# First graph layer: natural rows in three slots, degrees inside the third transform, fourth transform behind four pairs

### What does this kernel compute?

```python
def _L0_gnn_ref(x, adj, W, b):            # x: 2048 x 256, adj: 2048 x 2048
    EPS = 1e-08
    deg = adj.sum(axis=1)
    dis = (deg + EPS) ** (-0.5)
    a_norm = dis[:, None] * adj * dis[None, :]
    h = a_norm @ x
    return h @ W.T + b
x = _layernorm(x + _L0_gnn_ref(x, adj, L0_gnn_W, L0_gnn_b), axis=-1)
x = _layernorm(x + _L1_gnn_ref(...), axis=-1)
...
```

### Which lines change?

The natural rows get three slots in `A[3]`, beside the turned features and the weight; rows 8, 9 and 10 are loaded ahead of the third columns without a wait, and each slot's own unit of `A[3]` is loaded when its rows are summed. The degrees of chunk 0 run between the two halves of the third transform, and VectorE makes the first two low parts behind their sum. The fourth transform moves behind the first four pairs, with its copies on ScalarE. The second chunk is scaled behind the seventh high part, and the last gate weights and the bias get semaphores of their own.

```diff
--- before.py
+++ after.py
@@ -234,13 +234,15 @@
         first_use = {c: min(n for n, p in enumerate(pairs0) if p[0] >= c * TC) for c in range(NC)}
 
         turned_after = (28, 30, 31)
-        rows_summed_after = {7: 9, 8: 11, 9: 8, 11: 10, 14: 13, 15: 12, 16: 15, 17: 14}
+        rows_summed_after = {4: 8, 5: 9, 8: 11, 9: 12, 10: 13, 11: 14, 13: 15}
+        NS0 = NU - 1
 
         x_loaded = [sem(f"x_loaded{q}") for q in range(NU)]
-        w0_loaded, zeros_made = sem("w0_loaded"), sem("zeros_made")
+        w0_loaded, b0_loaded, zeros_made = sem("w0_loaded"), sem("b0_loaded"), sem("zeros_made")
+        gates_loaded = sem("gates_loaded")
         a_loaded = [[sem(f"a_loaded{c}_{q}") for q in range(NU)] for c in range(NC)]
-        nat_loaded = [sem(f"nat_loaded{i}") for i in range(2)]
-        nat_summed = [sem(f"nat_summed{i}") for i in range(2)]
+        nat_loaded = [sem(f"nat_loaded{i}") for i in range(NS0)]
+        nat_summed = [sem(f"nat_summed{i}") for i in range(NS0)]
         deg_summed = sem("deg_summed")
         deg_out, deg_read, dis_ready = sem("deg_out"), sem("deg_read"), sem("dis_ready")
         xt_out, xt_copied = sem("xt_out"), sem("xt_copied")
@@ -259,7 +261,16 @@
 
         def natural_slot(t):
 
-            return A[NC - 1][:, NT - UJ:NT, :] if t % 2 == 0 else ring[:, 0:UJ, :]
+            i = t % NS0
+            return A[NC - 1][:, UJ * i:UJ * i + UJ, :]
+
+        def natural_turn(t):
+
+            return len(range(NT // 2 + (t - NT // 2) % NS0, t, NS0))
+
+        def naturals_until(t, i):
+
+            return sum(1 for r in range(NT // 2, t) if r % NS0 == i)
 
         def raw_features(t):
             return XW[:, t, :]
@@ -276,15 +287,10 @@
 
             def load_natural(t):
 
-                if t == 9:
-                    sp.wait_ge(done0, 2)
-                elif t == 8:
-                    sp.wait_ge(xw_out, 2 * NC)
-                    sp.wait_ge(wlr_out, 1)
-                else:
-                    sp.wait_ge(nat_summed[t % 2], (t - 8) // 2)
+                if natural_turn(t):
+                    sp.wait_ge(nat_summed[t % NS0], natural_turn(t))
                 sp.dma_start(natural_slot(t).rearrange("p r n -> p (r n)"), adj_rows[t, :, :])\
-                    .then_inc(nat_loaded[t % 2], 16)
+                    .then_inc(nat_loaded[t % NS0], 16)
 
             load_x(0)
             sp.dma_start(W0T[:, :, :], weight("W0T")).then_inc(w0_loaded, 16)
@@ -300,25 +306,24 @@
             sp.dma_start(WsaT, weight("W_saT")).then_inc(gw_loaded, 16)
             for q in range(NU):
                 load_unit(1, q)
+            load_natural(8)
+            load_natural(9)
+            load_natural(10)
             load_unit(2, 0)
             load_unit(2, 1)
-            load_natural(9)
-            sp.dma_start(bias0[:, :], T["b0"].partition_broadcast(P)).then_inc(w0_loaded, 16)
+            sp.dma_start(bias0[:, :], T["b0"].partition_broadcast(P)).then_inc(b0_loaded, 16)
             load_natural(11)
-            load_natural(8)
-            load_all(sp, [(GW[:, 2, :], T["Wa"][0, D:2 * D].partition_broadcast(P)),
-                          (GW[:, 3, :], T["Wb"][0, D:2 * D].partition_broadcast(P))], w0_loaded)
             load_unit(2, 2)
             load_unit(2, 3)
-            load_natural(10)
-            load_unit(3, 0)
-            load_natural(13)
-            load_unit(3, 1)
-            load_unit(3, 2)
-            load_natural(12)
-            load_natural(15)
-            load_natural(14)
-            sp.wait_ge(nat_summed[0], 4)
+            for t in range(12, NT):
+                load_natural(t)
+            for q in range(NS0):
+                sp.wait_ge(nat_summed[(q + 1) % NS0], naturals_until(NT, (q + 1) % NS0))
+                load_unit(3, (q + 1) % NS0)
+            sp.wait_ge(xw_out, 2 * NC)
+            sp.wait_ge(wlr_out, 1)
+            load_all(sp, [(GW[:, 2, :], T["Wa"][0, D:2 * D].partition_broadcast(P)),
+                          (GW[:, 3, :], T["Wb"][0, D:2 * D].partition_broadcast(P))], gates_loaded)
             load_unit(3, NU - 1)
 
         @parts.gpsimd
@@ -337,7 +342,7 @@
                 pool.tensor_tensor(dis[:, t], dis[:, t], mhalf[:, :], ALU.pow).then_inc(dis_ready, 1)
 
             def add_bias(c):
-                pool.wait_ge(w0_loaded, 64)
+                pool.wait_ge(b0_loaded, 16)
                 pool.wait_ge(xt_out, DK * (c + 1))
                 for t in chunk_tiles(c):
                     pool.tensor_tensor(X[:, t, :], X[:, t, :], bias0[:, :], ALU.add).then_inc(bias_added0, 1)
@@ -352,6 +357,7 @@
             add_bias(3)
             for c in range(NC):
                 inverse_roots(pool, TC, c, var0, roots0)
+            pool.wait_ge(gates_loaded, 32)
 
         @parts.scalar
         def _(act):
@@ -388,27 +394,32 @@
 
             def sum_natural(t):
 
-                act.wait_ge(nat_loaded[t % 2], 16 * ((t - 8) // 2 + 1))
+                act.wait_ge(nat_loaded[t % NS0], 16 * natural_turn(t) + 16)
                 row = natural_slot(t).rearrange("p r n -> p (r n)")
-                act.activation(row, row, ACT.Copy, accum_out=deg[:, t:t + 1]).then_inc(nat_summed[t % 2], 1)
+                act.activation(row, row, ACT.Copy, accum_out=deg[:, t:t + 1])\
+                    .then_inc(nat_summed[t % NS0], 1)
 
             copy_turned(0)
             copy_features(0)
+            copy_turned(1)
             high(0)
             high(1)
-            for c in (1, 2):
-                copy_turned(c)
-                copy_features(c)
+            copy_features(1)
+            copy_turned(2)
+            copy_features(2)
+            scale_features(0)
             copy_turned(3)
-            scale_features(0)
-            copy_features(3)
             high(2)
             high(3)
             for n in range(PAIRS0, len(pairs0)):
                 high(n)
                 if n in rows_summed_after:
                     sum_natural(rows_summed_after[n])
-                for c in range(1, NC):
+                if n == 7:
+                    copy_features(3)
+                    scale_features(1)
+                    sum_natural(10)
+                for c in range(2, NC):
                     if n == first_use[c] + 1:
                         scale_features(c)
             for n in range(DK * (NC - 1)):
@@ -441,6 +452,8 @@
                                              XT0[:, k, (2 * p + j) * P:(2 * p + j) * P + P], W0T[:, k, :],
                                              start=(k == 0), stop=(k == DK - 1))
                     last.then_inc(xw_out, 1)
+                    if m == 2 * 2:
+                        degrees(0)
 
             def degrees(c):
 
@@ -494,16 +507,18 @@
             transform(1)
             turn_x(2)
             transform(2)
-            degrees(0)
             turn_x(3)
-            transform(3)
             pe.wait_ge(zeros_made, 1)
             pe.wait_ge(features0, 2)
             for n in range(len(pairs0)):
+                if n == 2:
+                    pe.wait_ge(xt_copied, DK * NC)
                 product(n)
                 if n == 3:
                     degrees(1)
+                    transform(3)
                     attention_vectors()
+                    pe.wait_ge(xw_copied, 2 * NC)
                 if n in turned_after:
                     for i in range(DK):
                         prepare_job(pe, DK * turned_after.index(n) + i)
@@ -538,8 +553,8 @@
             def natural_columns(c):
 
                 t = slice(TC * c, TC * c + TC)
-                for i in range(2):
-                    v.wait_ge(nat_summed[i], 2 * (c - 1))
+                for i in range(NS0):
+                    v.wait_ge(nat_summed[i], naturals_until(TC * c + TC, i))
                 v.tensor_scalar(dis[:, t], deg[:, t], EPS_DEG, None, ALU.add).then_inc(deg_read, 1)
 
             def split_features(c):
@@ -575,20 +590,20 @@
             v.tensor_scalar(zeros[:, :], ones[:, :], 0.0, None, ALU.mult).then_inc(zeros_made, 1)
             add_degrees(0, 0)
             add_degrees(0, 1)
-            low(0)
-            low(1)
             add_degrees(0, 2)
             add_degrees(0, 3)
             sum_degrees(0)
-            v.wait_ge(gw_loaded, 32)
-            for k in range(2 * DK):
-                v.tensor_scalar(avec[:, k * P:k * P + P], ones[:, :], asa[:, k:k + 1], None,
-                                ALU.mult).then_inc(avec_made, 1)
+            low(0)
+            low(1)
             degree_columns(0)
             add_degrees(1, 0)
             split_features(0)
             low(2)
             low(3)
+            v.wait_ge(gw_loaded, 32)
+            for k in range(2 * DK):
+                v.tensor_scalar(avec[:, k * P:k * P + P], ones[:, :], asa[:, k:k + 1], None,
+                                ALU.mult).then_inc(avec_made, 1)
             add_degrees(1, 1)
             add_degrees(1, 2)
             add_degrees(1, 3)
@@ -752,8 +767,6 @@
         def _(sp):
 
```

(2 more changed lines are left out.)

### Where does the old version spend its time?

One profiled execution on the slowest core, in us unless ns is written; L12 is line 12 of the kernel. 1 busy time (PEld: TensorE's weight loads), 2 busy tenths in 40 slices (PEclk: granted clock), 3 DMA queues, 4 the chain that ended last, 5 costly groups with the idle time before them and its releaser, 6 DMA issues.

```text
span 702.1 us, 10424 instructions
## 1 busy us (share of the span) xinstructions
PE 652.1 (93%) x3936; PEld 574.8 (82%) x3936; DVE 576.5 (82%) x1034; ACT 382.1 (54%) x603; POOL 147.9 (21%) x144
## 2 busy tenths in 40 slices
PE   5999699999799999999989889999999999899994
PEld 4789699989799999999977668887887877688883
DVE  3584469879778889999999999799899889775673
ACT  3435573244536565655589879568568334234320
POOL 0112351125023334344226000010010026200000
PEclk9999899999999999999999999999999999899998
DMA  8938934000131222132242323212211362445400
GB/s 308 375 132 280 392 123 165 1 1 0 61 121 61 99 83 110 72 120 102 79 128 63 117 93 98 82 62 90 91 60 61 102 216 82 143 148 191 162 30 30
DMA packets 37632, 83.10 MB, mean 118 GB/s; under 512 B 3152, under 2 KB 9936, under 8 KB 34512
## 3 DMA queue, kind: packets, MB, share of 16 engines
q1 hardware_dynamic: 37584, 82.46, 34.0%
HBM read 80.35 MB, written 2.10 MB: 117 GB/s over the span
## 4 chain that ended last, share of the span: by engine, by line
PE 56%; DVE 25%; issue 10%; ACT 4%; DMA 3%; POOL 1%; DVEq 0%; POOLq 0%; SPq 0%; ACTq 0%
PE PS L821 10%; PE PS L160 10%; PE PS L484 9%; PE PS L1533 8%; PE PS L174 6%; PE PS L792 6%; PE PS L809 3%; DVE Zacc L1648 3%; PE PS L440 2%; DVE EL L1584 2%; DVE EM L1576 2%; DVE ML L1243 2%; DVE ring L985 1%; DVE WL L996 1%; DMA A<-adj 1%
## 5 line engine op out<-in xcount | busy, mean ns | idle before, releaser
L1243 DVE TENSOR_TENSOR ML<-ring,MH 128x1024 fp32r<-128x1024 f32 x58 | 71.6, 1238 | 18.1 <-ACT MH L1329 17.5
L201 POOL TENSOR_TENSOR rstd<-rstd,mhalf 128x4 f32<-128x4 f32 x12 | 16.0, 1331 | 314.4 <-DVE rstd L196 314.4
L484 PE MATMUL PS<-UH,MH 128*128 128x256 f32 x256 | 73.9, 289 | 7.8 <-DVE UL L549 7.8
L887 ACT ACTIVATE WH<-PS 128x512 fp32r<-128x512 f32 x64 | 37.8, 593 | 72.2 <-PE PS L809 72.2
L821 PE MATMUL PS<-UH,WH 128*128 128x256 f32 x256 | 75.8, 296 | 0.3 <-DVE WL L996 0.3
L484 PE MATMUL PS<-UL,MH 128*128 128x256 f32 x256 | 73.4, 287 | 0.0
L484 PE MATMUL PS<-UH,AL 128*128 128x256 f32 x256 | 73.4, 287 | 0.0
L821 PE MATMUL PS<-UH,WL 128*128 128x256 f32 x256 | 72.8, 284 | 0.0
L821 PE MATMUL PS<-UL,WH 128*128 128x256 f32 x256 | 72.8, 284 | 0.0
L1329 ACT ACTIVATE MH<-ring 128x1024 fp32r<-128x1024 f32 x32 | 33.9, 1061 | 54.3 <-PE PS L1533 45.4
L957 POOL TENSOR_TENSOR row_dots<-X,GW 128x256 f32<-128x256 f32 x64 | 51.9, 841 | 49.6 <-DVE X L1030 45.3
(11 more groups left out here) (192 smaller groups left out, 1916.5 us busy)
## 6 DMA issues: line engine op xcount, KB each, us to landing
ring<-adjT SPq DMA_DIRECT2D x20, 1024.0 KB, 5.1
ring<-adj SPq DMA_DIRECT2D x20, 1024.0 KB, 4.8
ring<-adjT SPq DMA_DIRECT2D x32, 512.0 KB, 3.8
A<-adjT SPq DMA_DIRECT2D x12, 1024.0 KB, 13.5
A<-adj SPq DMA_DIRECT2D x4, 1024.0 KB, 8.1
X<-x SPq DMA_DIRECT2D x4, 512.0 KB, 10.1
out<-X SPq DMA_DIRECT2D x4, 512.0 KB, 5.0
bias<-b SPq DMA_DIRECT2D x3, 128.0 KB, 4.6
```

What stands on the lines that cost most here:

```text
L484: last = pe.matmul(PS[:, 2 * c + i // 2, (i % 2) * D:(i % 2) * D + D], m, u[:, t + r, :], start=False, stop=(t + r == NT - 1 and k == 2 an ...
L887: act.activation(WH[:, UJ * g:UJ * g + UJ, :].rearrange("p t i -> p (t i)"), PS[:, 4 + g % 2, :], ACT.Copy).then_inc(turned_high, 1)
L1243: eng.tensor_tensor(ML2[:, h % HS, :, :], raw, MH2[:, h % HS, :, :].bitcast(F32), ALU.subtract).then_inc(half_low, 1)
```

### What were the times without the change?

| | before |
|---|---|
| median of 3 runs | 704.19 us (703.89 to 704.24) |
| the profiled execution | 703.89 us, span 702.1 us |
| TensorE busy | 652.1 us (93%) |
| VectorE busy | 576.5 us (82%) |
| ScalarE busy | 382.1 us (54%) |
| mean transfer rate | 118 GB/s |

### Did it help?

The edit saved 1.2% of the run time.

The median after is 695.38 us (695.13 to 696.65) against 704.18 us before: a ratio of 0.9879 (95% interval 0.9862 to 0.9897), about 8.8 us less.

A forecast was written before the change was run, and what follows sets the result against it. The prediction took TensorE's product pairs in the first 82 us, stopped twice, as the place where the change acts. Removed losses of -9.0 us plus 1.0 for slower products gave -8.0: 696.2 us, range 693.0 to 700.0.

The forecast's parts named there:

- Both losses at tiles 8 to 11: TensorE around 80.72 us: 6.7 us without work, then 2.3 us more for the next 144 products; both go, -9.0 us.
- ScalarE's last sum: ScalarE, before the pair on tile 8: last sum near 71 us, features of tiles 8 to 11 near 72, needed at 73.8.
- three slots that belong to nobody else: Loads of natural rows: rows 8 to 10 load without a wait and the queue is held up less; part of -9.0 us.
- The earlier start of the products: Front of the first layer: products start near 29.6 us, but the fifth pair near 50.3, as before (50.35); little gain.
- TensorE was to idle 2.7 us: After the first four pairs, ending near 41 us: TensorE idles some 2.7 us, as the second degrees wait for VectorE's six additions.
- About 1.0 us is lost to slower products: Products behind the new idle time: half of the 2.3 us, about 1.0 us with the rounding, is lost.

### Why was the prediction right, and where its steps were off?

The kernel went from 704.18 to 695.38 us; 696.2 was forecast. **The main cause is that TensorE no longer waits 6.66 us for the degrees of tiles 8 to 11, nor runs slowly behind that wait.** What lets it go on is that ScalarE sums the first natural rows earlier, so that a slot comes free earlier and the load queue moves on: before, the queue stood still from about 40.5 to 54.7 us. With the place of one sum moved in the kernel before, and nothing else, the queue went on at 46.1 us, the wait was gone, and the time fell to 0.9871 of before (the whole change: 0.9879). By the traces, that one move gives 8.1 of the 9.65 us that the first layer gained.

- **Both losses at tiles 8 to 11 go, forecast as -9.0 us.** Right. The idle time of 6.66 us went to none, and the 2.3 us lost to slow products was 2.8 by the trace after: 144 products take 17.27 us there, against 19.81 and 17.50 in two runs of 144 before. The granted clock of those 20 us rose from 0.87 to 1.00. The times were forecast well too: ScalarE's last sum was put near 71 us and the features of tiles 8 to 11 near 72; the sum ended at 71.16, and VectorE began the features' low parts at 71.59. The degrees were not what these features waited for any more: the rows of tiles 8 to 11 were summed by 56.3 us, and the scaling stands behind the sums of tiles 12 to 15 in ScalarE's order.
- **The mechanism: three slots that belong to nobody else, so that loads don't wait.** It was named, but the wrong half of it was put first. The queue was held by the order of ScalarE's work: the first sum stood behind the scaling of chunk 1, which waits for the degrees of that chunk until 49.17 us, while ScalarE was idle for 8.33 us ahead of it. With the old two slots and that sum ahead of the scaling, the last block that tiles 8 to 11 need was issued at 58.90 instead of 64.56 us, which is enough. With the new slots and the first sums put behind that scaling, the time was 0.9951 of before: the slots alone keep less than half of the gain (in part, perhaps, because the late sums crowd ScalarE). What they, with their order of loads and sums, do remove is one more small wait: 1.63 us before tile 12, left when only the sum is moved, are not there after the whole change.
- **The earlier start of the products gains little.** Right. With the start as before (degrees behind the third transform, fourth transform ahead of the pairs) and the new slots and sums kept, the kernel took 695.99 us (0.986 of before); with the new start and the old slots, 703.07 (0.9964), and that, by its trace, through an earlier first sum. Products start earlier, at 30.29 instead of 33.78 us, but the fourth transform then stands behind them, and the fifth pair starts at 50.15 instead of 50.35.
- **TensorE was to idle 2.7 us between the fourth pair and the degrees of chunk 1.** Wrong in place, though the start of the fifth pair came out (forecast 50.3, measured 50.15). The four pairs were to take from 29.6 to 41; they took from 29.75 to 43.91, since the first 48 products ran in 7.25 us, where the next 48 took 5.74, and the opening of two result banks (1.17 us) was left out. VectorE's additions for these degrees were done at 43.31, so there was no second wait.
- **About 1.0 us is lost to slower products behind the new idle time.** The step that was off. The slow stretch came (1.5 us in the first pairs, behind 2.17 us of idle time), but it took up time in which TensorE would have waited for VectorE's additions: it could delay the fifth pair by 0.6 us at most (43.91 against 43.31). Without the 1.0, the forecast was -9.0 against the 9.65 us that the first layer gained. Of these, 0.85 us did not show in the span: behind a wait early in the second layer, eight transposes and 48 products took 9.33 us instead of 8.41, at a granted clock of 0.70 instead of 0.80, though the change does not touch that layer. The same stretch took from 8.37 to 9.19 us in the traces of four other variants of the first layer and followed neither the slots nor the new start nor the sums. By luck this 0.85 took the place of the 1.0, and the sum, -8.0, came near the measured -8.8. What makes the clock rise later in some traces stays open.

### What carries over to other kernels?

When a load waits for its buffer, look at what frees the buffer, and then at what stands ahead of that instruction on its own engine: an engine with 8 us of idle time ahead of a wait may hold the freeing instruction just behind it. Moving that one instruction is to be tried before buffers are added. And work moved off the start of a chain gains little if it comes back ahead of the next link: the products started 3.5 us earlier, the fourth transform then stood behind them, and the fifth pair gained 0.2 us. Last, a gain of 1% is to be read at the end of the stage that was changed, too: here a stretch of the next layer varied by almost 1 us from trace to trace.

### What did the runs show of the hardware?

Idle time was followed by slower TensorE work in some places and not in others. In the kernel after, the granted clock was 1.00 from 24.70 to 27.50 us; behind 2.17 us of idle time the products then start at half rate. The timeline of TensorE after has both rates:

```profile
31.10 0.42 PE L497 MATMUL PS<-UL,MH 128*128 128x256 f32 x1
31.31 0.42 PE L497 MATMUL PS<-UH,AL 128*128 128x256 f32 x1
...
34.06 0.28 PE L497 MATMUL PS<-UL,MH 128*128 128x256 f32 x1
34.18 0.28 PE L497 MATMUL PS<-UH,AL 128*128 128x256 f32 x1
```

Starts lie 0.21 us apart at first and 0.12 later, and the granted clock of 30 to 35 us was 0.66: part of it at 1.2 GHz, part at 2.4. With the first sums late, 2.47 us of idle time were followed at once by the full rate: 288 products in 34.79 us, at a granted clock of 1.00. And behind a wait of 3.7 us in the second layer, the same in all six traces, the clock of the next 56 matmuls lay between 0.70 and 0.80. So here the length of the wait alone did not decide. The Trainium skill, "TensorE: Matmul & The Clock Gate", Part 1, says that "the default state is throttled, and activity releases the throttle"; the trace agrees for the first pairs, which begin at 0.21 us and reach 0.12 while the engine works. The same part gives the distance of matmul starts at the full clock as columns over 2.4 GHz and about 2.5 ns, which would be 0.109 us for 256 columns, an estimate; the trace has 0.120, and the measurement decides.
